# One row scale for the quantised feed-forward: LayerNorm and RMSNorm folded together, and a new order of the steps

### What does this kernel compute?

```python
def _layernorm(x, eps=1e-5):
    return (x - mean(x)) / sqrt(var(x) + eps)

def rmsnorm(x, g):
    return x * rsqrt(mean(x * x) + 1e-6) * g

def activation_quant(x):                       # per row
    scale = 127.0 / maximum(max(abs(x)), 1e-5)
    return clip(round(x * scale), -128, 127) / scale

def bitlinear(x, w, g):                        # the forward value
    return activation_quant(rmsnorm(x, g)) @ weight_quant(w).T

def _L1_ffn_ref(x, w_in, g_in, w_out, g_out):  # w_in 1024 x 192, w_out 192 x 512
    up, gate = split(bitlinear(x, w_in, g_in), 2)
    return bitlinear(silu(gate) * up, w_out, g_out)

h = h + _L1_ffn_ref(_layernorm(h), w_in, g_in, w_out, g_out)
```

### What was edited?

The value that goes to the quantiser is (h - mean) times two row factors times g. Before, ScalarE wrote the rows of the LayerNorm into `xb` (`norm4`), VectorE multiplied them by g, and GpSimd made both row factors and the quantiser's scales. Now VectorE writes (h - mean) * g from `h` in one operation per tile (`gain4`), and one row scale, of the variance alone, stands for both norms; it is applied with the output scale. The floor of the quantiser becomes a row scalar (`LEAST`, `STEP`) against which VectorE compares the peak in the new `step4` and `step5`; the reciprocal of that is itself the scale of the rounding, so `round4` and `round5` wait for the reciprocal and no longer for GpSimd's `scale4` and `scale5`. The steps `minus4`, `coef4`, `norm4`, `floor4` and `floor5` are gone, `var4` is new, and `coef5` is now `rinv5`. All of `AT` has new numbers (two of its rows are shown); the code of the other steps stays.

```diff
--- before.py
+++ after.py
@@ -35,6 +35,7 @@
 DECAY, WRITE = 0.95, 0.1
 LN_EPS, RMS_EPS, Q_EPS = 1e-5, 1e-6, 1e-5
 MAGIC = 12582912.0
+Q_STEP = Q_EPS / 127.0
 PAIRS = [(0, 2), (2, 4), (4, 6), (6, 7)]
 
 
@@ -151,11 +152,11 @@
 
     tiles = range(*PAIRS[p])
     steps = [("op", g, p, j) for j in tiles]
-    steps += [(name, g, p) for name in ("h3", "stats4", "aggr4", "minus4", "coef4", "norm4", "rinv4", "gain4", "peak4", "floor4", "rcp4", "scale4",
+    steps += [(name, g, p) for name in ("h3", "stats4", "aggr4", "var4", "rinv4", "gain4", "peak4", "step4", "rcp4", "scale4",
                                         "round4", "qx", "qt", "qturn")]
     for j in tiles:
         steps += [(name, g, j) for name in ("fi", "sgl", "y2", "square", "gain5", "peak5")]
-    return steps + [(name, g, p) for name in ("coef5", "floor5", "rcp5", "scale5", "round5", "q2", "q2t", "q2turn", "out", "o", "store")]
+    return steps + [(name, g, p) for name in ("rinv5", "step5", "rcp5", "scale5", "round5", "q2", "q2t", "q2turn", "out", "o", "store")]
 
 
 def streams():
@@ -172,49 +173,49 @@
 
 
 AT = dict(
...
-    back00=[1263, 1265, 1276, 1282, 1285, 1326, 1333, 1344, 1349, 1353, 1373, 1380, 1389, 1426, 1446, 1459, 1488, 1505, 1525, 1548, 1557, 1583, 1584, 1655, 1667, 1695, 1697, 1700, 1725, 1750, 1726, 1770, 1774, 1786, 1849, 1855, 1878, 1880, 1882, 1883, 2117],
...
-    back13=[2020, 2026, 2028, 2029, 2034, 2038, 2046, 2054, 2050, 2051, 2055, 2056, 2059, 2062, 2069, 2071, 2077, 2078, 2081, 2087, 2089, 2096, 2098, 2100, 2104, 2107, 2112, 2114, 2115, 2121, 2127, 2128, 2129, 2131],
...
+    back00=[1030, 1036, 1070, 1089, 1115, 1180, 1194, 1173, 1204, 1215, 1345, 1270, 1359, 1373, 1420, 1433, 1511, 1523, 1538, 1561, 1586, 1666, 1566, 1579, 1580, 1605, 1628, 1783, 1638, 1809, 1818, 1859, 1833, 1875, 1879, 1923, 1935, 1982, 2067],
...
+    back13=[1993, 1996, 2000, 2005, 2009, 2022, 2018, 2026, 2029, 2035, 2040, 2039, 2043, 2046, 2051, 2054, 2061, 2065, 2079, 2082, 2087, 2083, 2093, 2094, 2112, 2097, 2101, 2104, 2106, 2108, 2113, 2115],
...
 )
 
 
@@ -378,7 +379,7 @@
         nhalf, magic, eps = sb("nhalf", [TT, J]), sb("magic", [TT, 1]), sb("eps", [TT, 1])
         stats, stats_b = sb("stats", [TT, J, 6]), sb("stats_b", [TT, J, 6])
         aggr, aggr_b = sb("aggr", [TT, J, 2]), sb("aggr_b", [TT, J, 2])
-        small, small_b = sb("small", [TT, 15, J]), sb("small_b", [TT, 15, J])
+        small, small_b = sb("small", [TT, 16, J]), sb("small_b", [TT, 16, J])
         h = sb("h", [TT, NG, J, D])
         xln = sb("xln", [TT, J, D])
         xT = sb("xT", [DH + 1, 2, GT])
@@ -417,7 +418,7 @@
         qtmp, ones = cv(128, [2 * 2 * FH]), cv(128, [128])
         rlog, rpick, rgath, rdiag = cv(128, [UNITS]), cv(N, [128]), cv(128, [KU, 32]), cv(128, [UNITS, N])
 
-        RSTD, RINV, PEAK, QS, SC, SS, T1, T2, RINV2, QS2, PEAK2, SC2, SHIFT, MINUS, VAR = range(15)
+        RSTD, RINV, PEAK, QS, SC, SS, LEAST, STEP, RINV2, QS2, PEAK2, SC2, SHIFT, MINUS, VAR, RW = range(16)
 
         def pair(i, p, of=small):
             return of[:, i, slice(*PAIRS[p])]
@@ -830,20 +831,18 @@
                         act.wait_ge(*done("inp", s + (p == 1), IC - 1))
                     act.wait_ge(*done(f"tr{name[4]}", g, p))
                     act.activation(xT[0:DH, :, a * TT:b * TT], ps(f"tr{name[4]}", g, p)[0:DH, 0:2 * w].rearrange("p (e w) -> p e w", e=2), ACT.Copy).then_inc(sems[name], 1)
-                elif name in ("minus1", "minus2", "minus3", "minus4"):
-
-                    g, p = key
-                    of, to = (aggr_b, small_b) if name == "minus4" else (aggr, small)
+                elif name in ("minus1", "minus2", "minus3"):
+
+                    g, p = key
                     act.wait_ge(*done(f"aggr{name[5]}", g, p))
                     act.wait_ge(*done("nhalf"))
-                    act.activation(pair(VAR, p, to), of[:, slice(*PAIRS[p]), 1], ACT.Identity, bias=eps[:, 0:1])
-                    act.activation(pair(MINUS, p, to), of[:, slice(*PAIRS[p]), 0], ACT.Copy, scale=-1.0).then_inc(sems[name], 1)
-                elif name in ("norm1", "norm2", "norm3", "norm4"):
-                    g, p = key
-                    to, of = (xb, small_b) if name == "norm4" else (xln, small)
+                    act.activation(pair(VAR, p), aggr[:, slice(*PAIRS[p]), 1], ACT.Identity, bias=eps[:, 0:1])
+                    act.activation(pair(MINUS, p), aggr[:, slice(*PAIRS[p]), 0], ACT.Copy, scale=-1.0).then_inc(sems[name], 1)
+                elif name in ("norm1", "norm2", "norm3"):
+                    g, p = key
                     act.wait_ge(*done(f"coef{name[4]}", g, p))
                     for j in range(*PAIRS[p]):
-                        ins = act.activation(to[:, j, :], h[:, g, j, :], ACT.Identity, scale=one(RSTD, j, of), bias=one(SHIFT, j, of))
+                        ins = act.activation(xln[:, j, :], h[:, g, j, :], ACT.Identity, scale=one(RSTD, j), bias=one(SHIFT, j))
                     ins.then_inc(sems[name], 1)
                 elif name == "gelu":
                     g, p, k = key
@@ -952,13 +951,13 @@
                     act.activation(sgl[:, j % 2, :], y2[:, j, :], ACT.Square, accum_out=one(SS, j, small_b)).then_inc(sems[name], 1)
                 elif name == "round4":
                     g, p = key
-                    act.wait_ge(*done("scale4", g, p))
+                    act.wait_ge(*done("rcp4", g, p))
                     for j in range(*PAIRS[p]):
                         ins = act.activation(xb[:, j, :], xb[:, j, :], ACT.Identity, scale=one(QS, j, small_b), bias=magic[:, 0:1])
                     ins.then_inc(sems[name], 1)
                 elif name == "round5":
                     g, p = key
-                    act.wait_ge(*done("scale5", g, p))
+                    act.wait_ge(*done("rcp5", g, p))
                     for j in range(*PAIRS[p]):
                         ins = act.activation(y2[:, j, :], y2[:, j, :], ACT.Identity, scale=one(QS2, j, small_b), bias=magic[:, 0:1])
                     ins.then_inc(sems[name], 1)
@@ -1043,6 +1042,7 @@
                     dve.tensor_scalar(wsc[:, 4:6], wsc[:, 2:4], Q_EPS, None, ALU.max).then_inc(sems[name], 1)
                 elif name == "qinv":
                     dve.wait_ge(*done("qfloor"))
+                    dve.tensor_scalar(wsc[:, 8:10], wsc[:, 4:6], Q_STEP, None, ALU.mult)
                     dve.reciprocal(wsc[:, 6:8], wsc[:, 4:6]).then_inc(sems[name], 1)
                 elif name == "qw":
 
@@ -1165,20 +1165,39 @@
                     for j in range(a, b):
                         ins = dve.bn_stats(stats_b[:, j, :], h[:, g, j, :])
                     ins.then_inc(sems[name], 1)
+                elif name == "var4":
+
+                    g, p = key
+                    dve.wait_ge(*done("aggr4", g, p))
+                    dve.tensor_scalar(pair(VAR, p, small_b), aggr_b[:, slice(*PAIRS[p]), 1], (1.0 + RMS_EPS) * Q_STEP ** 2, RMS_EPS * LN_EPS * Q_STEP ** 2,
+                                      ALU.mult, ALU.add).then_inc(sems[name], 1)
                 elif name == "gain4":
-                    g, p = key
-                    a, b = PAIRS[p]
-                    dve.wait_ge(*done("norm4", g, p))
-                    dve.tensor_tensor(xb[:, a:b], xb[:, a:b], gin[:].unsqueeze(1).to_broadcast([TT, b - a, D]), ALU.mult).then_inc(sems[name], 1)
+
+                    g, p = key
+                    dve.wait_ge(*done("aggr4", g, p))
+                    if g == p == 0:
+                        dve.wait_ge(begun[4], W_Q)
+                    for j in range(*PAIRS[p]):
+                        ins = dve.scalar_tensor_tensor(xb[:, j, :], h[:, g, j, :], aggr_b[:, j, 0:1], gin[:], ALU.subtract, ALU.mult)
+                    ins.then_inc(sems[name], 1)
                 elif name == "peak4":
                     g, p = key
                     a, b = PAIRS[p]
                     dve.wait_ge(*done("gain4", g, p))
                     dve.tensor_reduce(pair(PEAK, p, small_b), xb[:, a:b], AX_X, ALU.max, apply_absolute_value=True).then_inc(sems[name], 1)
+                elif name in ("step4", "step5"):
+
+                    g, p = key
+                    peak = PEAK if name == "step4" else PEAK2
+                    dve.wait_ge(*(done("peak4", g, p) if name == "step4" else done("peak5", g, PAIRS[p][1] - 1)))
+                    dve.wait_ge(*done(f"rinv{name[4]}", g, p))
+                    dve.scalar_tensor_tensor(pair(peak, p, small_b), pair(peak, p, small_b), 1.0 / 127.0, pair(LEAST if name == "step4" else STEP, p, small_b),
+                                             ALU.mult, ALU.max).then_inc(sems[name], 1)
                 elif name in ("rcp4", "rcp5"):
                     g, p = key
-                    dve.wait_ge(*done(f"floor{name[3]}", g, p))
-                    dve.reciprocal(pair(T1, p, small_b), pair(PEAK if name == "rcp4" else PEAK2, p, small_b)).then_inc(sems[name], 1)
+                    dve.wait_ge(*done(f"step{name[3]}", g, p))
```

(83 more changed lines are left out.)

59 lines of the change are left out of this document (18 added, 41 removed).

### Where does the old version spend its time?

How to read it: one execution, slowest core, us unless ns; L and a number is a source line. 1 busy time by engine, 2 the same in 40 slices (tenths; PEclk the granted TensorE clock), 3 DMA queues, 4 the chain that set the end, 5 groups by cost and what they waited for, 6 DMA issues and landing times.

```text
span 494.2 us, 6971 instructions; the slowest of 8 cores (487.9 to 494.2 us)
## 1 busy us (share of the span) xinstructions
PE 421.7 (85%) x1949; PEld 293.4 (59%) x1949; DVE 385.6 (78%) x703; ACT 354.7 (72%) x817; POOL 329.8 (67%) x499
## 2 busy tenths in 40 slices
PE   2799999999999999999999999985666778768455
PEld 2698999876686666777565766541323335434325
DVE  0215540554889999999999999999999999977754
ACT  0234616447999889977999986695748899967664
POOL 0000021202788768999959899998678999999883
PEclk9889999999999999999999999998798989978955
DMA  7995101005940006960009910002393000000001
GB/s 213 214 187 145 58 4 55 1 0 150 277 157 1 0 1 128 196 156 0 2 5 264 268 67 1 0 2 59 112 169 110 1 1 0 1 15 15 21 0 51
DMA packets 17976, 38.39 MB, mean 78 GB/s; under 512 B 3617, under 2 KB 13505, under 8 KB 17842
## 3 DMA queue, kind: packets, MB, share of 16 engines
q1 hardware_dynamic: 16210, 37.73, 30.0%
q10 hardware_dynamic: 1728, 0.21, 0.6%
HBM read 36.53 MB, written 1.40 MB: 77 GB/s over the span
## 4 chain that ended last, share of the span: by engine, by line
PE 34%; DVE 21%; POOL 18%; issue 11%; ACT 11%; DMA 4%; SPq 1%; DVEq 0%; POOLq 0%; ACTq 0%
PE bank L714 10%; DVE ssm_mem L1149 8%; POOL ssm_mem L1293 6%; DVE ssm_mem L1137 4%; DMA front_mem<-in_xt 4%; ACT bank L914 3%; PE bank L661 3%; DVE ssm_mem L1117 3%; PE bank L651 3%; PE bank L604 2%; POOL front_mem L1329 2%; PE bank L680 2%; DVE front_mem L1172 2%; PE bank L576 2%; ACT L914 2%
## 5 line engine op out<-in xcount | busy, mean ns | idle before, releaser
L1293 POOL TENSOR_TENSOR ssm_mem<-ssm_mem 128x448 f32<-128x448 f32 (+1 forms) x192 | 178.5, 948 | 23.8 <-ACT ssm_mem L927 14.3
L714 PE MATMUL bank<-ssm_mem,ident 128*128 128x448 f32 (+1 forms) x384 | 162.5, 535 | 30.3 <-POOL ssm_mem L1293 22.0
L1149 DVE TENSOR_TENSOR_SCAN ssm_mem<-bank,ssm_mem 128x452 f32<-128x452 f32 (+1 forms) x192 | 180.0, 965 | 3.9 <-ACT bank L914 1.6
L714 PEld LDWEIGHTS bank<-ssm_mem,ident 128*128 128x128 f32 x384 | 67.5, 198 | 91.1 <-POOL ssm_mem L1293 60.6
L914 ACT ACTIVATE bank<-ssm_mem,amat 128x448 f32<-128x448 f32 (+1 forms) x192 | 108.1, 578 | 15.1 <-DVE ssm_mem L1149 13.4
L1137 DVE TENSOR_TENSOR ssm_mem<-bank,ssm_mem 128x448 f32<-128x448 f32 (+1 forms) x156 | 82.4, 549 | 3.4 <-PE bank L714 3.3
L1237 POOL TENSOR_TENSOR small<-small,nhalf 112x2 f32<-112x2 f32 (+1 forms) x24 | 16.4, 685 | 49.2 <-ACT small L840 49.2
L1282 POOL TENSOR_TENSOR ssm_mem<-ssm_mem 128x448 f32<-128x448 f32 (+1 forms) x36 | 36.6, 1017 | 12.9 <-PE bank L714 7.7
L680 PE MATMUL bank<-xT,winp 96*128 96x448 f32 (+1 forms) x96 | 36.9, 513 | 2.0 <-ACT ssm_mem L866 1.4
L914 ACT ACT_TABLE_LOAD x28 | 35.9, 1283 | 0.7 <-DVE ssm_mem L1149 0.2
L651 PE MATMUL bank<-xT,wfi 96*128 96x224 f32 (+1 forms) x192 | 35.4, 334 | 0.7 <-ACT ssm_mem L886 0.5
(11 more groups left out here) (158 smaller groups left out, 714.5 us busy)
## 6 DMA issues: line engine op xcount, KB each, us to landing
ssm_mem<-rows_scratch SPq DMA_DIRECT2D x15, 896.0 KB, 10.2
ssm_mem<-rows_scratch SPq DMA_DIRECT2D x16, 672.0 KB, 6.1
front_mem<-in_xt SPq DMA_DIRECT2D x6, 672.0 KB, 12.9
out_tiles<-h SPq DMA_DIRECT2D x6, 168.0 KB, 2.1
ssm_mem<-in_q_in SPq DMA_DIRECT2D x1, 768.0 KB, 17.9
front_mem<-in_xt SPq DMA_DIRECT2D x2, 336.0 KB, 5.0
ssm_mem<-in_x0t SPq DMA_DIRECT2D x1, 588.0 KB, 5.5
wtok<-in_w_tok SPq DMA_DIRECT2D x1, 576.0 KB, 6.4
```

The costliest lines, as they stand in the source:

```text
L714: pe.matmul(images(bank[:, YBANK, :], s), ident[:], carried(st[:, i % STBUF, :], s)[:, :, 1:], start=n == 0, stop=n == N - 1).then_inc(sem ...
L1149: dve.tensor_tensor_scan(st[:, i % STBUF, 0:n], bank[:, i % RATES, 0:n], st[:, i % STBUF, 0:n], 0.0, ALU.mult, ALU.add).then_inc(sems[name ...
L1293: pool.tensor_tensor(part, part, images(bc[:, 1, n, :], s), ALU.mult).then_inc(sems[name], 1)
```

### How long did it take before?

| | |
|---|---|
| time, median of 3 runs | 495.64 us (494.92 to 497.62) |
| profiled execution, core 0 (the slowest) | span 494.2 us |
| spans of the eight cores | 487.9 to 494.2 us |
| PE busy | 421.7 us (85%), 1949 matmuls |
| DVE busy | 385.6 us (78%), 703 instructions |
| ACT busy | 354.7 us (72%), 817 instructions |
| POOL busy | 329.8 us (67%), 499 instructions |
| start of the last of 192 scans (DVE) | 447.6 us |

### What was expected?

VectorE sets the pace from about 150 to 350 us, then GpSimd's chain of waits to the end. 495.6 - 3.3 - 1.5 - 2 - 2 + 2.5 gives 489.3 us; predicted 489.5, between 484 and 498.5.

### Did it help?

New time over old: 0.9685, so faster.

The changed kernel takes 480.76 us (median of 4) against 495.28 us for the kernel before; the ratio is 0.9685 (95% interval 0.965 to 0.972), so it is 3.15% faster. Disturbed executions, one of which reads 523.59 us, are left out of all ratios here; in one experiment they were half of the executions, and there the ratio is to be read and not the median.

A forecast was written before the change was run, and what follows sets the result against it.

The forecast's parts named there:

- the chain of small GpSimd operations: From 350 us to the end: tiny linked GpSimd operations on per-row scalars, between large multiplies, carry the chain of waits.
- the last 40 us: End of the kernel: gains of 3.3 us (floor), 1.5 us (scale) and 2 us (second norm with row pass).
- the 30 us ahead of them: Stretch before the last 40 us: the same small operations in its chain, a gain of 2 us.
- the floor: Three GpSimd operations behind the peak, 4.8 us, replaced by one VectorE operation per call: about 3.3 us net gain.
- the scale: Its last GpSimd operation (1.2 us) and partner no longer hold the rounding but still occupy GpSimd: 1.5 us gain.
- the second norm: On GpSimd, three operations go and one is added; with LayerNorm's power and shift, some 1.3 us per pair.
- the row pass: ScalarE's 0.53 us per tile goes; with the LayerNorm and second-norm savings, 2 us in the last 40 us.
- the sum: Whole kernel: 495.6 - 3.3 - 1.5 - 2 - 2 + 2.5, giving 489.3 us.
- crossings between engines: Each new one costs a little; with VectorE's new work where it is full, 2.5 us back.
- The price of the gain pass: On VectorE: 0.34 us for one tile becomes one operation per tile, with no real gain or loss.
- The 24 small VectorE operations: New tiny operations on VectorE, 4 us in all, about half landing where VectorE is full.
- the other side: New order places the first image group's output work earlier; scans end later than the tail shortens: 499 us; slower 0.17.

### Why was the prediction right in its direction and wrong in its size?

**Main cause.** The gain of 14.5 us comes from new operations and new order together, and neither has it alone. With the new operations in the old order the kernel took 0.9941 of the time before, with the old operations in the new order 1.0034, with both 0.9685. Since each of the two was run without the other, this is shown and not argued. It is shown for these two orders only: whether a third order, made for the old operations, would gain as much was not run. One part is independent: the order of the opening (all steps up to the first of the 192 scans), worth 3 to 4 us. Made new alone, with the new operations and the rest in the old order, it took the ratio from 0.9941 to 0.9862, clear of the noise; put back to old alone in the changed kernel it gave 0.9744 against 0.9685, where the intervals overlap, with the first scan 3.6 us later on the median core. The rest is made by the operations letting VectorE be filled: its idle time from the first scan to the end fell from 29.7 to 14.9 us (sums of the medians of the cores), with its busy time in that stretch nearly unchanged (341.8 and 343.0 us). Both halves of the operations are needed for it: with the LayerNorm's row pass put back alone the ratio was 0.9877, with the quantiser's floor and scale put back alone 0.9872, some 9 us each, where both together cost 17 us.

**That the chain of small GpSimd operations set the tail, and that taking them out would shorten it: right in kind.** The prediction gave the last 40 us and the 30 us ahead of them 8.8 us, on the floor, the scale, the second norm and the row pass. The stretch from the last scan to the end went from 46.9 to 38.8 us. With the floor and scale put back on GpSimd alone, in the new order, it was 48.1 us, and VectorE's reciprocal waited 5.7 us in it for the floor; with the LayerNorm's row pass put back alone it was 42.2 us. But the prediction priced the operations alone, without the order, and alone, in the old order, they gave 4.3 us in the tail, none in the scans, and 2.9 us of time (ratio 0.9941), where the sum had 6.3 us net. That the changed kernel's tail came near to 8.8 us is the new order's doing, which the sum did not hold, and so is luck.

**That the scans would lose time: wrong, and the largest miss.** The prediction charged 2.5 us for VectorE's new work where it is full, and for crossings between engines. The stretch from the first to the last scan became 5.5 us shorter. Two things are behind that.

- The gain no longer waits for a round trip. It now needs only the row's mean, so the order can place it soon behind the statistics. With the old operations in the new order, VectorE waited 7.9 us in the scans for ScalarE's row pass and was idle for 21.9 us there, against 8.9 us in the changed kernel; with the row pass put back alone the idle time was 21.6 us (7.6 us of it the same wait), and the scans took 327.1 us instead of 319.1. In the scans this is the larger half of the operations: the floor and scale put back alone cost 2.5 us there, and most of their loss lay in the tail.
- The order, with the new operations, takes busy time of VectorE out of the scans: 316.6 us in the old order, 310.4 in the new one. By steps, the gain passes go from 11.3 to 6.7 us for the same nine operations, and 4.5 us of the quantiser's last steps move into the tail, where VectorE has room since the small operations are gone; 2.6 us of the first steps move the other way, and the small new operations take 1.5 us more. That is 5.0 of the 6.2 us. This part is read from the traces and their sums; no run changed it by itself.

**The price of the gain pass: misread.** The prediction took 0.34 us for one tile, the shortest gain pass of the kernel before, and found no gain or loss in the new form. The longest one was 5.46 us, and also over one tile. All eight gain passes cost 14.9 us before, and the fourteen of the new form cost 11.0 us. Most of that saving is the order's and not the new form's: in the old order the fourteen cost 13.1 us, and the eight old passes cost 7.3 us in the new order. At their shortest (0.34 us for one tile, 0.56 for two; 0.40 for one tile in the new form) the eight would take 4.0 us and the fourteen 5.6 us, an estimate from the traces, so the new form by itself is a little dearer. The excess is time for which VectorE is held while GpSimd has operations running: in the old order one pass took 5.46 us, and 5.53 us with the new operations at the same place, and every such pass ended a fixed time after a GpSimd operation ended (0.21 to 0.23 us for one tile). The Trainium skill, "SBUF — State Buffer", section "Who interferes with whom", says that a VectorE instruction with two SBUF inputs contends with a GpSimd instruction that reads SBUF. Its section "SBUF: two separate sides" says that whichever of the two starts first has the shared ports for its whole instruction and the other is fully blocked. The traces agree with both, and the trace of the kernel before goes past the second: the hold of 5.46 us spans six GpSimd operations.

**The 24 small VectorE operations: mis-sized.** The prediction gave them 4 us, by the reciprocal's 0.17 us, and counted about half of that as a loss. They cost 9.3 us (`var4` 2.9, `step4` and `step5` 6.4, mean of four cores). Their median is indeed 0.16 to 0.18 us, but single ones took 1.0 and 1.5 us, while the reciprocal beside them never took more than 0.17 us. Of this error of 5.3 us, 3.9 us were made up by the gain passes, for which the prediction had no change.

**The opening: left out.** The prediction put it at nothing. The first scan starts 4.8 us earlier on the median core, with only one small new operation (0.17 us, in `qinv`) ahead of it. On the slowest cores TensorE executed 119 token matmuls up to the first scan, in 21.1 us, where it had been 123 in 23.9 us, and its wait for a copy by ScalarE fell from 2.9 to 0.7 us. Which of the opening's new places gave the gain was not run. The list itself showed that every number had changed; the prediction used this only as a risk. It said that the time would end on the other side if the early output work delayed the scans. It did not happen with the new operations, and with the old ones (ratio 1.0034) it was not the scans that got longer (324.8 us, before 324.6) but the tail, 50.2 us instead of 46.9.

### What carries over to other kernels?

An order made for one set of operations can be worth little, or less than nothing, with another: judge operations and order together, and when both change, run each alone before naming a cause. Where an engine is 99% busy, look at the maximum and the sum of a row as well as its median, since part of the busy time may be another engine's hold. An operation whose inputs are ready earlier can be worth more than its own time, because it lets the list fill the bottleneck engine sooner.

### What did the hardware show that was not expected?

- A VectorE operation on SBUF tiles can be held over many GpSimd operations in a row: 5.46 us for a 0.34 us multiplication. But a hold does not always last until GpSimd pauses: of 933 holds in the traces of all kernels here (operations over 0.25 us longer than the fastest of their shape), 534 ended while the next GpSimd operation had already begun. What decides it is open. The scans, which read one input from PSUM and one from SBUF, never took over 1.10 us in the same stretch, and the peak's reduction never over 0.55 us.
- Even operations of 112 x 2 elements are held, one with a single SBUF tensor as its input (`var4`, 0.14 us at least and 1.01 us at most). On the last tile, where it has 112 x 1 elements, `var4` never took over 0.21 us in any run. The Trainium skill, "SBUF — State Buffer", section "Who interferes with whom", names `tensor_scalar` among the operations that can take the port shared with GpSimd when their operands meet certain conditions, and the trace is in line with that.
